# Side pixels by one masked product per pair of channels, q channels mixed without a split, and later tap and corner transfers

### What does this kernel compute?

```python
qkv = jnp.einsum('oc,bchw->bohw', w_qkv, x)            # 384 channels, x is 8 x 128 x 64 x 64
dw = jax.lax.conv_general_dilated(qkv, w_dw, window_strides=(1, 1), padding=[(2, 2), (2, 2)],
                                  dimension_numbers=('NCHW', 'OIHW', 'NCHW'), feature_group_count=384)
agg = jnp.einsum('goi,bgihw->bgohw', w_pw, dw.reshape(B, 48, 8, H, W)).reshape(B, 384, H, W)
ms = jnp.concatenate([qkv, agg], axis=1)
# per head of 8 channels, over all tokens n:
q, k, v = relu(ms[q]), relu(ms[k]), pad_one(ms[v])
kv = jnp.einsum('bhnd,bhne->bhde', k, v)
out = jnp.einsum('bhnd,bhde->bhne', q, kv)
out = out[..., :-1] / (out[..., -1:] + 1e-15)
# then a 1x1 projection, a batch norm and the addition of x
```

### Which lines change?

The left and right columns of a pair's rim are made by one GpSimd instruction over 64 partitions, a product with a mask of four columns from the constants, in place of two additions of zero over 32 partitions each. The mix of q uses one float32 product, as that of k does, so that the halves of the turned channels and of the diagonal matrix are no longer made. The four transfers that clear corners in side_pixels are issued in the last two slots of the first batch, and the first two tap transfers in the first two slots of the last batch.

```diff
@@ -156,10 +157,9 @@
                 sp.dma_start(side_dram[:, i, rows:rows + 2, bass.ds(to, length)], src).then_inc(stored, 16)
 
 
-def clear_corners(sp, keep, side_dram):
-
-
-    for i in range(2):
+def clear_corners(sp, keep, side_dram, i):
+
+
         for below in range(2):
             rows = 2 * PATCH_ROWS + 4 * below
             edge = (BATCH_TILES - STEP_TILES) * D if below else 0
@@ -351,16 +351,17 @@
                             sp.wait_ge(keep["side_stored"], 16 * SIDE_COPIES * (ib - 1))
                     side_copies(sp, raw_dram, side_dram, ib - 1, copies, keep["side_stored"])
 
-            clear_corners(sp, keep, side_dram)
-            for s in range(2):
-                load_taps(sp, args, keep, 0, s)
             for j in range(BATCH_STEPS):
                 slot(0, j)
+                if j >= BATCH_STEPS - 2:
+                    clear_corners(sp, keep, side_dram, j - (BATCH_STEPS - 2))
             with sp.Fori(1, B - 1) as ib:
                 for j in range(BATCH_STEPS):
                     slot(ib, j)
             for j in range(BATCH_STEPS):
                 slot(B - 1, j)
+                if j < 2:
+                    load_taps(sp, args, keep, 0, j)
             for j in range(3):
                 slot(B, j)
             for j in range(UNROLL):
@@ -770,14 +767,12 @@
                         pool.wait_ge(halo_loaded[s], 16 * (FIRST_PARTS if s < 2 else 2))
                 if past(pair, PAIRS):
                     pool.wait_ge(dw_mm, pair - PAIRS + 1)
-                src = halo[s][:].rearrange("p (r t) d -> p d r t", t=STEP_TILES)
-                dst = rim[k][:].rearrange("p c (r t) -> p c r t", t=STEP_TILES)
-                for quadrant, t, done in ((2, 1, left_done), (3, 0, side_done)):
-                    part, tiles = slice(quadrant * QUADRANT, (quadrant + 1) * QUADRANT), slice(t, t + STEP_TILES - 1)
-                    shape = [QUADRANT, 2, TILES // STEP_TILES, STEP_TILES - 1]
-                    pool.tensor_tensor(dst[part, :, :, tiles], src[part, 2 * k:2 * k + 2, :, tiles],
-                                       zero[part, 0].unsqueeze(1).unsqueeze(1).unsqueeze(1).to_broadcast(shape), ALU.add).then_inc(done, 1)
-                    pool.wait_ge(done, pair + 1)
+                sides = slice(2 * QUADRANT, P)
+                src = halo[s][sides, :, 2 * k:2 * k + 2].rearrange("p (r t) c -> p c r t", t=STEP_TILES)
+                dst = rim[k][sides].rearrange("p c (r t) -> p c r t", t=STEP_TILES)
+                inside = spread(spread(keep["consts"][sides, EDGEMASK:EDGEMASK + STEP_TILES], 1, TILES // STEP_TILES), 1, 2)
+                pool.tensor_tensor(dst, src, inside, ALU.mult).then_inc(side_done, 1)
+                pool.wait_ge(side_done, pair + 1)
 
             def group(h, s):
                 for k in range(PAIRS):
@@ -790,14 +785,7 @@
                         pool.wait_ge(pw_mm, HEAD_CHUNKS * (h - 1) + CHUNKS * (s + 1))
                     tiles = spread(keep["consts"][:, TILEMASK:TILEMASK + SET_TILES], 1, D)
                     weights = spread(keep["pw"][:, bass.ds((s * HEADS + h) * D, D)], 2, SET_TILES)
-                    if s == 0:
-                        pool.tensor_tensor(pw_hi[:], tiles, weights, ALU.mult).then_inc(pw_hi_made, 1)
-                        pool.tensor_tensor(pw[s][:], tiles, weights, ALU.mult).then_inc(pw_made, 1)
-                        pool.wait_ge(pw_hi_made, h + 1)
-                        pool.wait_ge(pw_made, h + 1)
-                        pool.tensor_tensor(pw_lo[:], pw[s][:], pw_hi[:].bitcast(F32), ALU.subtract).then_inc(pw_ready, 1)
-                    else:
-                        pool.tensor_tensor(pw[s][:], tiles, weights, ALU.mult).then_inc(pw_ready, 1)
+                    pool.tensor_tensor(pw[s][:], tiles, weights, ALU.mult).then_inc(pw_ready, 1)
                     pool.wait_ge(pw_ready, 2 * h + s + 1)
 
             pool.wait_ge(rims_cleared, 1)
@@ -837,10 +825,6 @@
                 if past(chunk, 2):
 
                     pe.wait_ge(tr_out, chunk - 1)
-                    if s == 0 and q >= 2:
-                        pe.wait_ge(tr_lo, CHUNKS * h + q - 1)
-                    if s == 1 and q < 2:
-                        pe.wait_ge(tr_lo, CHUNKS * h + q + 3)
                 for i in range(4):
                     mm = pe.transpose(ps_tr[q % 2][:, i, :], dw[s][:, 4 * q + i, :], ident)
                 mm.then_inc(tr_mm, 1)
@@ -850,19 +834,13 @@
                 chunk = HEAD_CHUNKS * h + CHUNKS * s + q
                 if q == 0:
                     pe.wait_ge(pw_ready, 2 * h + s + 1)
-                if s == 0:
-                    pe.wait_ge(tr_lo, CHUNKS * h + q + 1)
-                else:
-                    pe.wait_ge(tr_out, chunk + 1)
+                pe.wait_ge(tr_out, chunk + 1)
                 if past(chunk, 2):
                     pe.wait_ge(pw_out, chunk - 1)
+                diag = pw[s][:].rearrange("p d t -> p (d t)")
                 if s == 0:
-                    hi, lo = (half[:].rearrange("p d t -> p (d t)") for half in (pw_hi, pw_lo))
-                    pe.matmul(ps_pw[q % 2][:], hi, dw_hi[q % 2][:], start=True, stop=False)
-                    pe.matmul(ps_pw[q % 2][:], lo, dw_hi[q % 2][:], start=False, stop=False)
-                    mm = pe.matmul(ps_pw[q % 2][:], hi, dw_lo[q % 2][:], start=False, stop=True)
+                    mm = pe.matmul(ps_pw[q % 2][:], diag, dw_t[q % 2][:], start=True, stop=True)
                 else:
-                    diag = pw[s][:].rearrange("p d t -> p (d t)")
                     for i in range(4):
                         mm = pe.matmul(ps_pw[q % 2][:, i, :], dw_t[q % 2][:, i, :], diag, start=True, stop=True)
                 mm.then_inc(pw_mm, 1)
@@ -928,7 +906,7 @@
                 act.wait_ge(tr_mm, chunk + 1)
                 if past(chunk, 2):
                     act.wait_ge(pw_mm, chunk - 1)
-                act.copy((dw_t if s else dw_hi)[q % 2][:], ps_tr[q % 2][:]).then_inc(tr_out, 1)
+                act.copy(dw_t[q % 2][:], ps_tr[q % 2][:]).then_inc(tr_out, 1)
 
             def mixed(h, s, q):
                 chunk = HEAD_CHUNKS * h + CHUNKS * s + q
@@ -984,11 +962,6 @@
                 dve.tensor_copy(dst[QUADRANT:2 * QUADRANT, :, :, 0:BATCH_TILES - STEP_TILES],
                                 src[0:QUADRANT, :, :, STEP_TILES:BATCH_TILES]).then_inc(rim_done, 1)
 
-            def turned_lo(h, q):
-
-                dve.wait_ge(tr_out, HEAD_CHUNKS * h + q + 1)
-                dve.tensor_tensor(dw_lo[q % 2][:], ps_tr[q % 2][:], dw_hi[q % 2][:].bitcast(F32), ALU.subtract).then_inc(tr_lo, 1)
-
             def convolved(h, s, k):
                 pair = HEAD_PAIRS * h + PAIRS * s + k
                 dve.wait_ge(dw_mm, pair + 1)
@@ -1023,11 +996,6 @@
 
             def slot(h, s):
                 for k in range(PAIRS):
-                    if within(h, HEADS) and s > 0:
-                        if k > 0 and s == 1:
-                            turned_lo(h, k - 1)
-                        elif k == 0 and s == 2:
-                            turned_lo(h, CHUNKS - 1)
                     ahead = back(h, s, -((k + LEAD) // PAIRS), KINDS)
                     if within(ahead[0], HEADS):
                         take_rim(*ahead, (k + LEAD) % PAIRS)
@@ -1423,6 +1391,9 @@
     a[:, DIMSEL:DIMSEL + D] = p[:, None] // SET_TILES == np.arange(D)
     a[:, BATCHROW:BATCHROW + B] = p[:, None] // KVE == np.arange(B)
 
+    a[:, EDGEMASK:EDGEMASK + STEP_TILES] = 1.0
+    a[2 * QUADRANT:3 * QUADRANT, EDGEMASK] = a[3 * QUADRANT:, EDGEMASK + STEP_TILES - 1] = 0.0
+
     for s in range(2):
         a[:, HEADROWS + s * C:HEADROWS + (s + 1) * C] = p[:, None] % QUADRANT == s * HEADS + p // D
     return a
```

More of the change, by code:

```diff
@@ L68 @@
 BATCHROW = DIMSEL + D
-HEADROWS = BATCHROW + B
+EDGEMASK = BATCHROW + B
+HEADROWS = EDGEMASK + STEP_TILES
 CONSTS = HEADROWS + 2 * C
@@ L626, in phase_b @@
         taps, halo = keep["taps"], keep["halo"]
-        zero = sb("zero", [P, 1])
         own = [sb(f"own{k}", [P, 2, TILES]) for k in range(PAIRS)]
@@ L631, in phase_b @@
         pw = [sb(f"pw_diag{s}", [P, D, SET_TILES]) for s in range(2)]
-        pw_hi, pw_lo = sb("pw_diag_hi", [P, D, SET_TILES], F32R), sb("pw_diag_lo", [P, D, SET_TILES], F32R)
         dw = [sb("dw0", [P, SETS, P]), staged[KINDS].rearrange("p (i e) -> p i e", e=P)]
@@ L635, in phase_b @@
         dw_t = [sb(f"dw_t{i}", [P, 4, P]) for i in range(2)]
-        dw_hi, dw_lo = ([sb(f"dw_t_{half}{i}", [P, 4, P], F32R) for i in range(2)] for half in ("hi", "lo"))
         q_agg, k_agg = (staged[KINDS + i].rearrange("p (i t) -> p i t", t=P) for i in (1, 2))
@@ L652, in phase_b @@
         halo_loaded = [sem(f"halo_loaded{s}") for s in range(KINDS)]
-        left_done, side_done, pw_ready, rims_cleared = sem("left_done"), sem("side_done"), sem("pw_ready"), sem("rims_cleared")
+        side_done, pw_ready, rims_cleared = sem("side_done"), sem("pw_ready"), sem("rims_cleared")
         own_done, rim_done = sem("own_done"), sem("rim_done")
```

(7 more changed lines are left out.)

### Where does the old version spend its time?

The page is one execution under the profiler, slowest core; times in us unless marked ns, Lnnn a source line. Parts: engine busy times, 40 slices in busy tenths (PEclk is TensorE's granted clock), DMA queues, the critical chain, the costliest instruction groups (busy, mean ns, idle before and its releaser), DMA issues. The chain is left out here.

```text
span 1360.6 us, 30826 instructions
## 1 busy us (share of the span) xinstructions
PE 1266.3 (93%) x9633; PEld 1054.1 (77%) x9633; DVE 1127.2 (83%) x2018; ACT 717.0 (53%) x1355; POOL 742.0 (55%) x655
## 2 busy tenths in 40 slices
PE   3999999999999669999999999999999979999999
PEld 3999999999999558788888888888888765555554
DVE  4787878788878659999999999999999747777776
ACT  2666666666666435566555555555565433333332
POOL 3333333333333169878888888888888523333331
PEclk8999999999999879999999999999999989999999
DMA  5378778768787699977767777778776236666663
GB/s 159 106 213 256 222 214 263 234 205 261 221 256 217 202 271 274 257 238 225 213 230 213 223 237 231 214 246 250 218 227 212 82 104 204 207 209 208 204 206 115
DMA packets 221650, 290.71 MB, mean 214 GB/s; under 512 B 15952, under 2 KB 165968, under 8 KB 209328
## 3 DMA queue, kind: packets, MB, share of 16 engines
q1 hardware_dynamic: 221616, 290.29, 70.4%
HBM read 188.80 MB, written 119.54 MB: 227 GB/s over the span
## 5 line engine op out<-in xcount | busy, mean ns | idle before, releaser
L778 POOL TENSOR_TENSOR rim<-halo,zero 32x384 f32<-32x384 f32 x384 | 450.2, 1172 | 117.1 <-PE ps_dw L829 64.9
L828 PE MATMUL ps_dw<-own,taps 128*128 128x256 f32 x768 | 234.9, 388 | 47.4 <-DVE raw_stage L1005 24.7
L924 ACT COPY own<-raw_stage 128x512 f32<-128x512 f32 x192 | 214.1, 1133 | 39.3 <-DMA raw_stage<-raw_qkv 22.2
L829 PE MATMUL ps_dw<-rim,taps 128*128 128x256 f32 x768 | 230.3, 382 | 0.0
L984 DVE COPY rim<-raw_stage 32x448 f32<-32x448 f32 x192 | 206.3, 1074 | 2.6
L828 PEld LDWEIGHTS ps_dw<-own,taps 128*128 128x128 f32 x768 | 132.2, 192 | 68.5 <-issue 57.1
L525 POOL TENSOR_TENSOR x_lo<-x_in,x_hi 128x512 fp32r<-128x512 f32 x64 | 81.5, 1274 | 175.6 <-ACT x_hi L476 175.6
L829 PEld LDWEIGHTS ps_dw<-rim,taps 128*128 128x128 f32 x768 | 147.2, 192 | 20.4
L982 DVE COPY rim<-raw_stage 32x448 f32<-32x448 f32 x192 | 148.9, 776 | 10.7 <-DMA raw_stage<-raw_qkv 4.8
L534 POOL TENSOR_TENSOR x_lo<-x,x_hi 128x512 fp32r<-128x512 f32 x64 | 82.3, 1286 | 112.2 <-ACT x_hi L504 112.2
L1199 PE MATMUL ps_p<-q_over_den,fold 128*128 128x512 f32 x256 | 126.7, 618 | 0.0
(11 more groups left out here) (149 smaller groups left out, 2898.8 us busy)
## 6 DMA issues: line engine op xcount, KB each, us to landing
taps<-in_taps SPq DMA_DIRECT2D x48, 1024.0 KB, 8.3
raw_stage<-raw_qkv SPq DMA_DIRECT2D x48, 1024.0 KB, 6.6
raw_qkv<-raw_stage SPq DMA_DIRECT2D x15, 3072.0 KB, 12.4
halo<-side_pixels SPq DMA_DIRECT2D x92, 191.2 KB
x_in<-in_x SPq DMA_DIRECT2D x64, 256.0 KB, 3.8
x_steps<-x SPq DMA_DIRECT2D x64, 256.0 KB, 3.6
q_aggregated<-raw_stage SPq DMA_DIRECT2D x16, 1024.0 KB, 6.2
raw_stage<-q_aggregated SPq DMA_DIRECT2D x64, 256.0 KB, 3.6
```

Of the source, the lines that this page charges most:

```text
L778: pool.tensor_tensor(dst[part, :, :, tiles], src[part, 2 * k:2 * k + 2, :, tiles], zero[part, 0].unsqueeze(1).unsqueeze(1).unsqueeze(1).to ...
L828: pe.matmul(ps_dw[k % 2][:, c, :], taps[s][:, 0, 2 * k + c, :], own[k][:, c, :], start=True, stop=False)
L829: mm = pe.matmul(ps_dw[k % 2][:, c, :], taps[s][:, 1, 2 * k + c, :], rim[k][:, c, :], start=False, stop=True)
L924: act.copy(own[k][:], raw[s][:, :, 2 * k:2 * k + 2].rearrange("p t c -> p c t")).then_inc(own_done, 1)
```

### How fast was the old version?

| | before |
|---|---|
| median of 3 runs | 1361.56 us |
| the profiled execution's own time, and its span | 1362.37 us, 1360.6 us |
| busy over the span: TensorE, VectorE, ScalarE, GpSimd | 1266.3, 1127.2, 717.0, 742.0 us |
| stage B, 700 to 800 us: TensorE, VectorE, ScalarE, GpSimd busy | 95.05, 96.27, 57.42, 80.82 of 100 us |
| granted TensorE clock in stage B | 1.00 |
| issues at the start: four corner transfers; two tap transfers; next x blocks | 12.68, 17.41, 21.18 us |

### What did the forecast say?

VectorE was taken to bound the middle stage, with TensorE taking over after the change; 1361.6 - 6 for the start - 13 for the heads = 1342.6, stated as 1342 us, range 1329 to 1354 us.

### Did it help?

The edit saved 3.2% of the run time.

The changed kernel takes 1319.35 us (median of 4 runs, 1316.05 to 1320.91), and the kernel before, run beside it, 1360.67 us (median of 4). The ratio is 0.9682 with a 95% interval of 0.9661 to 0.9703: 41.3 us less, where the forecast was 19 us. The profiled execution has a span of 1316.8 us, 43.8 us less than that of the kernel before.

A forecast was written before the change was run, and what follows sets the result against it.

The forecast's parts named there:

- The transfers at the start: Start: TensorE idles 7.49 us before its step at 32.05 us behind six transfers; issuing them later saves 6 us.
- the corner transfers in their new place: First batch: the corner transfers should cost nothing there, since blocks are asked for two steps ahead.
- The subtractions on VectorE: Middle stage: removing four L990 subtractions takes 2.7 us of VectorE per head; VectorE stops being the bound, TensorE takes over.
- The GpSimd product: Side columns: one instruction of 512 elements a partition, estimated at 1.5 us, against 2.4 us per pair.
- some more may come back: VectorE's rim copies, mean 1.086 us at L984, may be slowed by GpSimd's traffic; possible further gain, given no size.
- TensorE's need: Middle stage: TensorE's busy time becomes 35.1 + 0.8 = 35.9 us per head; with waits, a head takes 36.5 us.
- the float32 mix: Mix of q: an unsplit 512-column product takes 0.87 us against 0.67 for three split ones, 0.8 us more per head.
- 0.6 us of waits: Middle stage: about 0.6 us of TensorE waits left per head, from 2.4 us of idle time.
- The sum: Whole kernel: 1361.6 - 6 (start) - 13 (16 heads) = 1342.6 us, stated as 1342.
- the first heads: Middle stage: they share the DMA queue with the side copies, so 13 us of the 16 are counted.

### Why was the prediction wrong?

Direction right, size wrong: 19 us were forecast, 1342 us in a range of 1329 to 1354 us; 41.3 us were measured, 1319.35 us.

The main cause of the measured gain is the masked GpSimd product, through VectorE. GpSimd spends 1.40 us per pair of channels on the side columns instead of 2.36 us, and while a GpSimd instruction runs, VectorE's copies from SBUF to SBUF are held up. Put into the kernel before with only the later transfers beside it, the product gave 1325.4 us and cut a head of stage B from 37.43 to 35.56 us, 1.87 of the 2.23 us that the whole change takes off. With nearly all side work left out, the kernel before took 1313.2 us and its two copies per pair fell from 0.77 and 1.09 us to 0.57 and 0.56. With one more GpSimd instruction per pair that nobody waits for, the changed kernel went from 1319.4 to 1376.4 us, and its copies from 1.74 to 2.22 us per pair.

**The transfers at the start.** Forecast 6 us, since TensorE stood idle for 7.5 us behind six transfers. With them put back into the changed kernel, it took 1325.8 us: 6.5 us. The size was right, and in part by luck, for the idle time that the prediction counted is only about two thirds of it. With the transfers back TensorE's wait at its third step was 5.06 us against 0.71, 4.4 us more; beside that the granted clock fell to 0.50 in the wait, and the step itself took 8.63 us instead of 6.03, 2.6 us more. The prediction has no term for the clock. And it counted nothing for the corner transfers in their new place, where TensorE waits 1.50 us for a late x block and one step takes 8.49 us instead of 6.73, 1.8 us lost. The three make 5.2 us; stage B started 6.0 us earlier in the profiled execution.

**The subtractions on VectorE.** The prediction took away 4 x 0.68 us per head and concluded that VectorE then stops being the bound. This step failed: TensorE did become the bound in the changed kernel, but through the GpSimd product. With the subtractions gone and the old side additions kept, VectorE stayed busy for 96% (384.8 of 400 us) and a head took 36.89 us: only 0.54 us less. The copies grew from 1.86 to 2.00 us per pair and took back 1.7 of the 2.7 us; where the other 0.5 us went isn't shown. A busy time that contains waits for another engine isn't a need from which an instruction's duration can be subtracted. That VectorE's time set the pace was right: with four subtractions per head added to this kernel that nobody waits for, the head returned to 37.48 us.

**The GpSimd product.** Its duration was well estimated, 1.5 us against 1.40. But its effect was left at "some more may come back" and counted as nothing in the sum. This is the term that was mis-sized, and the larger one. Means of 1.09 us for one copy and 0.77 us for its twin of the same size were the sign in the trace of the kernel before: its timeline has copies of 0.56 us and copies of up to 1.35 us, and the long ones run beside GpSimd's instructions. Reading that would have given a VectorE need of 27 us per head without any interference (36.0 of busy time, less 12 x 0.73), below TensorE's work. How much of it would go with 1.40 us of GpSimd time instead of 2.36 us was still to be estimated: 0.30 us per pair went, 3.6 us per head, more than the subtractions' 2.7.

**TensorE's need.** The prediction took its busy time of 35.1 us per head as its work, added 0.8 us for the float32 mix and left 0.6 us of waits, for which it gives no reason: 36.5 us. The added work was right: a float32 product of 512 columns takes 0.86 us against 0.67 for the three split ones, and a head with TensorE never waiting takes 34.29 us with the split and 35.20 us in the changed kernel, 0.9 us more. The Trainium skill, page "FP8 and Floating Point Precision", section "TensorE Precision Notes", has true FP32 as four passes through the array; the trace agrees, with 0.86 us against starts 0.21 to 0.23 us apart for the split products of the same width. What was off is the base: 34.29 us, not 35.1. The 0.8 us between them, shown as busy, went when the waits went; that matmuls are shown longer behind a wait is a possible reason, which no run shows. And the waits did not stay at 0.6 us: in the changed kernel TensorE is busy for 99.93% of stage B's middle.

**The sum.** The prediction had 13 us for stage B, and the traces show 35 us: 2.23 us for each of the 16 heads where 1 us was forecast. Counting the first heads for less, 13 us instead of 16, was wrong too: the first head time fell from 38.6 to 35.1 us, more than the middle ones.

The Trainium skill, page "SBUF — State Buffer", section "Who interferes with whom", says that GpSimd's only SBUF ports are VectorE's second pair, and that for a VectorE instruction in a two-port mode, which a copy can enter, the pair is an exclusive lock: whoever starts first keeps it for the whole instruction while the other is blocked. The trace agrees for the copies: in the changed kernel the 105 between 600 and 960 us that began while GpSimd ran ended 0.41 to 0.44 us after its instruction's end, where an undisturbed one takes 0.56 us. It agrees the other way round too: a side product that began during a copy took up to 1.75 us, the others 1.31 to 1.35 us. By the same section a VectorE instruction with at most one SBUF input, outside those modes, is left alone by GpSimd; the trace agrees for the evictions from PSUM, which kept their 0.69 us in every kernel.

Two more things stay open. The two parts alone save 1.87 and 0.54 us per head, together 2.23 and not 2.41; the likely reason is that TensorE's 35.20 us is then the floor. And of the 9 us by which the two profiled executions differ before stage B, the transfers account for 6. The other 3 us arise at the same third step, where the kernel before waited 7.49 us and the changed kernel with the transfers back 5.06 us; why isn't shown.

### What carries over to other kernels?

Before subtracting an instruction from a busy engine, compare the shortest and the longest instance of its neighbours; a spread of 0.56 to 1.3 us for one shape is another engine's time, and it can take the gain back. Where VectorE copies within SBUF set the pace, look at the GpSimd work beside them and shorten it, here by more partitions and a mask in one instruction rather than two instructions over 32 partitions each. An engine that waits often can show more busy time than its work needs (TensorE 35.1 us against 34.29 here); a run that removes its waits gives the floor. A wait that lets the granted clock fall costs more than its own length, here 2.6 us on top of 4.4.

### What did the runs show of the hardware?

GpSimd's time did not double with the partitions: a product of 64 x 512 took 1.40 us where an addition of 32 x 384 took 1.18 us and one of 32 x 6 took 0.32 us. Freed time on a bounding engine was filled by longer waits inside its own instructions: without its subtractions, VectorE's busy share stayed at 96%, and the waits are shown as busy time. And an added GpSimd instruction whose result nobody reads, 1.22 us per pair, made the changed kernel 57 us slower (1376.37 against 1319.35) while GpSimd still had 16% idle time.
